# Summing the heads' value-bias rows as columns by TensorE instead of as a row by VectorE, in an fp32 decoder layer

### What is the reference?

```python
c_kv = _lin(hidden_states, W_DKV_w, W_DKV_b)
k = _lin(c_kv, W_UK_w, W_UK_b).reshape(b, s, H, D)
v = _lin(c_kv, W_UV_w, W_UV_b).reshape(b, s, H, D)     # H, D = 16, 128; c_kv has 128 columns
c_q = _lin(hidden_states, W_DQ_w, W_DQ_b)
q = _lin(c_q, W_UQ_w, W_UQ_b).reshape(b, s, H, D)
scores = jnp.einsum('bqhd,bkhd->bhqk', q, k) * scale
probs = jax.nn.softmax(scores, axis=-1)
attn = jnp.einsum('bhqk,bkhd->bqhd', probs, v).reshape(b, s, H * D)
output = _lin(attn, W_O_w, W_O_b)
```

### What does the change do?

The sum is kept as a column vector of four 128-row pieces, `ob_cols` (128 x 4), that begins as W_O_b. The M fold of a head gets four more products on TensorE, each of a 128 x 128 piece of the output weights with the head's value-bias column, into four free columns of the same PSUM bank; VectorE adds these four columns to `ob_cols`. The addition of 128 x 512 is gone. `pack` is loaded anew as soon as TensorE has made the head's last fold. In the last lap VectorE spreads each column over a 128 x 128 tile, and four products with the identity turn them into the same 128 x 512 tile as before.

```diff
-        ob_sum = sb("ob_sum", [P, D], F32, latents)
-        ob_ones = pack[:, 0:P]
+        ob_cols = sb("ob_cols", [P, KD], F32, latents)
+        ob_wide = pack[:, 0:KD * P]
...
-            for dst, src in ((projb, proj_b), (uqb, uq_b), (uvb, uv_b)):
+            for dst, src in ((projb, proj_b), (uqb, uq_b), (uvb, uv_b), (ob_cols, o_b)):
                 sp.dma_start(dst[:], src).then_inc(bias_loaded, 16)
-            sp.wait_ge(ob_zero, 1)
-            sp.dma_start(ob_sum[0:1, :], o_b).then_inc(bias_loaded, 16)
...
-            sp.wait_ge(ob_taken, 1)
+            sp.wait_ge(fold_product, 2)
             load_head(1)
-            sp.wait_ge(ob_taken, 2)
+            sp.wait_ge(fold_product, 4)
             load_head(2)
...
-                sp.wait_ge(ob_taken, 2 * pair + 1)
+                sp.wait_ge(att_product, splits["F", 4, 0] + PER_LAP * (pair - 1))
                 load_head(2 * pair + 1)
...
-                    sp.wait_ge(ob_taken, 2 * pair + 2)
+                    sp.wait_ge(att_product, splits["F", 6, 0] + PER_LAP * (pair - 1))
                     load_head(2 * pair + 2)
...
-            pool.memset(ob_sum[:], 0.0).then_inc(ob_zero, 1)
...
-            def add_head_bias(h):
-                hold(dve, ob_taken, h)
-                dve.scalar_tensor_tensor(ob_sum[:], pack[:, O_WO:O_WO + D], uvb[:, bass.ds(h, 1)], ob_sum[:],
-                                         ALU.mult, ALU.add).then_inc(ob_taken, 1)
-
-            def fold_low_part(kind, j, slot, src):
+            def fold_low_part(kind, h, j, slot, src):
 
                 if kind == "M":
                     dve.tensor_scalar(qb_now[:, j:j + 1], src[:, QC:QC + 1], SCALE, None, ALU.mult)
+                    dve.tensor_tensor(ob_cols[:], ob_cols[:], src[:, QC + 1:QC + 1 + KD], ALU.add)
                     return low(m_sb[:, 1, j, :], src[:, 0:QC], m_sb[:, 0, j, :], SCALE)
...
-                        if (kind, j) in (("M", 0), ("N", 1)):
-                            add_head_bias(2 * (u // LAP + lap + 1) + j)
...
-                        dve.wait_ge(ob_taken, H)
-                        dve.memset(ob_ones, 1.0).then_inc(ob_spread, 1)
+                        for k in range(KD):
+                            op = dve.tensor_copy(ob_wide[:, k * P:(k + 1) * P], ob_cols[:, k:k + 1].to_broadcast([P, P]))
+                        op.then_inc(ob_spread, 1)
...
-                    return pe.matmul(acc[:, QC:QC + 1], pack[:, O_UK:O_UK + KVC], uqb[:, bass.ds(h, 1)],
-                                     start=True, stop=True)
+                    pe.matmul(acc[:, QC:QC + 1], pack[:, O_UK:O_UK + KVC], uqb[:, bass.ds(h, 1)], start=True, stop=True)
+                    for k in range(KD):
+                        op = pe.matmul(acc[:, QC + 1 + k:QC + 2 + k], pack[:, O_WO + k * P:O_WO + (k + 1) * P],
+                                       uvb[:, bass.ds(h, 1)], start=True, stop=True)
+                    return op
...
-                        pe.matmul(bank[4][:], ob_ones, ob_sum[:], start=True, stop=True).then_inc(ob_product, 1)
+                        for k in range(KD):
+                            op = pe.matmul(bank[4][:, k * P:(k + 1) * P], ob_wide[:, k * P:(k + 1) * P], ident[:],
+                                           start=True, stop=True)
+                        op.then_inc(ob_product, 1)
```

More of the change, by code:

```diff
@@ L199, in decoder_kernel @@
         proj_product, proj_high, proj_split = trio("proj")
-        ob_zero = sem("ob_zero")
-        ob_taken = sem("ob_taken")
         ob_spread = sem("ob_spread")
@@ L941, in fold_first @@
                     dve.wait_ge(fold_high, 2 * j + i + 1)
-                    fold_low_part(kind, j, 0, bank[6 + i]).then_inc(fold_split, 1)
-                add_head_bias(j)
+                    fold_low_part(kind, j, j, 0, bank[6 + i]).then_inc(fold_split, 1)
             dve.wait_ge(x_loaded[0], 16)
@@ L977, in iteration @@
                         dve.wait_ge(att_high, split_no("F", u, 0, lap))
-                        fold_low_part(kind, j, (u // LAP + lap + 1) % 2, bank[4]).then_inc(att_split, 1)
-                        if (kind, j) in (("M", 0), ("N", 1)):
-                            add_head_bias(2 * (u // LAP + lap + 1) + j)
+                        fold_low_part(kind, None, j, (u // LAP + lap + 1) % 2, bank[4]).then_inc(att_split, 1)
                     if s == 1 and u == UNITS - LAP:
                         dve.wait_ge(att_split, split_no("F", u - 2, 0, 0))
-                        dve.wait_ge(ob_taken, H)
-                        dve.memset(ob_ones, 1.0).then_inc(ob_spread, 1)
+                        for k in range(KD):
+                            op = dve.tensor_copy(ob_wide[:, k * P:(k + 1) * P], ob_cols[:, k:k + 1].to_broadcast([P, P]))
+                        op.then_inc(ob_spread, 1)
                     if s == 3 and u == UNITS - LAP:
@@ L1532 @@
         "uv_b": columns(g["W_UV_b"]),
-        "o_b": g["W_O_b"].reshape(1, D),
+        "o_b": columns(g["W_O_b"]),
         "ctx_t": tiles(a["ctx_1024"].reshape(B * S, C).T),
```

### What did one profiled run look like?

One profiled execution on the slowest core, in us unless ns is written; L12 is line 12 of the kernel. 1 busy time (PEld: TensorE's weight loads), 2 busy tenths in 40 slices (PEclk: granted clock), 3 DMA queues, 4 the chain that ended last, 5 costly groups with the idle time before them and its releaser, 6 DMA issues.

```text
span 1550.9 us, 24495 instructions
## 1 busy us (share of the span) xinstructions
PE 1466.6 (95%) x7686; PEld 1237.6 (80%) x7687; DVE 896.6 (58%) x1822; ACT 677.6 (44%) x1426; POOL 607.1 (39%) x450
## 2 busy tenths in 40 slices
PE   5989999999999999999999988898999999999996
PEld 4767787887877878878778866778899888888995
DVE  5646666666666666666666667755533232323554
ACT  3345555555555545545555544433323444434221
POOL 0045444444444544545445761102552222331332
PEclk9999999999999999999999998997999999999999
DMA  4000202002002010020010100012452434352453
GB/s 167 16 1 1 85 1 70 16 0 69 15 2 83 0 69 15 0 69 15 8 61 1 35 14 14 1 56 91 163 184 70 160 134 137 124 179 88 147 165 108
DMA packets 39676, 102.19 MB, mean 66 GB/s; under 512 B 5617, under 2 KB 5617, under 8 KB 38226
## 3 DMA queue, kind: packets, MB, share of 16 engines
q1 hardware_dynamic: 24226, 48.54, 9.5%
q0 software_dynamic: 10080, 42.61, 7.8%
q10 hardware_dynamic: 5328, 10.49, 1.8%
HBM read 56.53 MB, written 36.70 MB: 60 GB/s over the span
## 4 chain that ended last, share of the span: by engine, by line
PE 72%; DVE 8%; DMA 7%; ACT 6%; issue 4%; POOL 1%; ACTq 1%; DVEq 0%; POOLq 0%; SPq 0%
PE bank L270 20%; PE bank L271 20%; PE bank L272 20%; PE bank L1311 6%; DMA picked<-sorted_rows,choice_row 3%; DMA rows<-sorted_rows 3%; DVE qT L906 2%; PE bank L1444 1%; ACT qT L740 1%; PE bank L1239 1%; PE bank L1408 1%; ACT probs L735 1%; PE bank L1235 1%; DVE xnT L903 1%; PE bank L1461 1%
## 5 line engine op out<-in xcount | busy, mean ns | idle before, releaser
L601 POOL TENSOR_SCALAR probs<-probs,rowinv 128x512 f32<-128x512 f32 x256 | 401.3, 1567 | 430.7 <-DVE rowinv L955 428.8
L688 ACT ACTIVATE pT<-bank 128x512 fp32r<-128x512 f32 x272 | 162.6, 598 | 363.5 <-PE bank L1311 354.3
L903 DVE SCALAR_TENSOR_TENSOR pT<-bank,pT 128x512 fp32r<-128x512 f32 x272 | 186.3, 685 | 62.0 <-ACT pT L688 62.0
L966 DVE TENSOR_REDUCE negmax<-bank 128x1 f32<-128x512 f32 x256 | 174.4, 681 | 59.0 <-PE bank L272 58.7
L735 ACT ACTIVATE probs<-bank,negmax 128x512 f32<-128x512 f32 x256 | 175.8, 687 | 37.3 <-DVE negmax L966 37.3
L270 PE MATMUL bank<-ew,xT 128*128 128x352 f32 (+1 forms) x544 | 181.8, 334 | 1.8 <-DVE xT L903 1.5
L272 PE MATMUL bank<-ew,xT 128*128 128x352 f32 (+1 forms) x544 | 175.9, 323 | 0.0
L271 PE MATMUL bank<-ew,xT 128*128 128x352 f32 (+1 forms) x544 | 175.6, 323 | 0.0
L1311 PEld LDWEIGHTS bank<-ident,probs 128*128 128x128 f32 x1024 | 126.8, 140 | 34.7 <-issue 0.2
L1311 PE MATMUL bank<-ident,probs 128*128 128x128 f32 x1024 | 153.0, 271 | 0.0
L637 POOL TENSOR_TENSOR ew<-ew_raw,ew 128x1408 f32 (+5 forms) x29 | 65.1, 2270 | 191.4 <-ACT ew L688 191.4
(11 more groups left out here) (197 smaller groups left out, 3089.4 us busy)
## 6 DMA issues: line engine op xcount, KB each, us to landing
sorted_rows<-zero_rows SPq DMA_DIRECT2D x56, 256.0 KB, 3.6
ew_raw<-gate_up_w POOLq DMA_DIRECT2D x10, 1408.0 KB, 6.2
pack<-heads_w SPq DMA_DIRECT2D x16, 576.0 KB, 4.0
rows<-sorted_rows SPq DMA_DIRECT2D x36, 256.0 KB, 2.7
sorted_rows<-y_out ACTq DMA_DIRECT2D x36, 256.0 KB, 2.0
rows<-xn SPq DMA_DIRECT2D x32, 256.0 KB, 2.5
ew_raw<-down_w POOLq DMA_DIRECT2D x20, 256.0 KB, 6.6
resid<-x SPq DMA_DIRECT2D x4, 1024.0 KB, 10.8
```

What stands on the lines that cost most here:

```text
L601: pool.tensor_scalar(probs[:, s, :], probs[:, s, :], rowinv[:, n % 8:n % 8 + 1], None, ALU.mult).then_inc(probs_ready, 1)
L688: return act.activation(dst, src, ACT.Copy, scale=scale)
L903: return dve.scalar_tensor_tensor(dst, src, scale, f32(hi), ALU.mult, ALU.subtract)
L966: dve.tensor_reduce(negmax[:, n % 8:n % 8 + 1], bank[s % 2][:], AX.X, ALU.max, negate=True).then_inc(negmax_ready, 1)
```

### How long did it take before?

| | before |
|---|---|
| time, median of 3 runs | 1554.13 us (1552.94 to 1554.28) |
| profiled execution | 1552.94 us, its span 1550.9 us |
| TensorE products, busy | 1466.6 us (95%) |
| TensorE weight loads, busy | 1237.6 us (80%) |
| VectorE, busy | 896.6 us (58%) |
| ScalarE, busy | 677.6 us (44%) |
| GpSimd, busy | 607.1 us (39%) |
| granted TensorE clock, mean | 0.982 |

### What was expected?

TensorE was taken to bound the attention stage; 12.5 us (14 heads) + 1.8 (two start-up heads) - 0.3 (closing product) - 0.5 (start-up return) = 13.5 us more, giving 1567.6 us, range 1563.0 to 1570.5.

### Faster or slower?

Slower: a run takes 0.87% more time than it did.

The changed kernel takes 1567.97 us, the median of four runs (1565.16 to 1571.18), against 1554.20 us of the kernel before (1552.94 to 1556.79, four runs). The ratio is 1.0087, with a 95% interval of 1.0063 to 1.0109: 13.8 us slower between the medians, 0.9%, and clear of the scatter of the runs.

What follows compares the result with a forecast made beforehand.

Steps and rivals of the forecast that it cites:

- main step: Attention stage: TensorE bounds it, so four added single-column products per head add 12.5 us over 14 heads.
- small terms: Start-up folds add 1.8 us; the closing product saves 0.3 us; freed VectorE time in the start-up may return 0.5 us.
- The two heads folded in the start-up: Start-up, where TensorE also goes straight on to projections: their added products cost up to 1.8 us.
- TensorE bounds the attention stage: Attention stage: TensorE is busy 198.04 of 200.00 us and waits only for short stretches before the folds.
- A single-column product costs what a full one costs: M fold: a single-column product of two passes costs 0.22 us; eight more passes cost 0.89 us a head.
- 12.5 us for 14 heads: Attention stage: eight more TensorE passes a head, at 0.89 us, in the 14 heads folded there.
- the load sets the pace: M fold: the weight load sets a pass's time, 0.111 us, although only one column moves.
- The addition was off the path: VectorE in attention: removing 742 ns per head, 11.9 us in all, takes nothing off the path that sets the end.
- a return at 0.5 us: Start-up, where TensorE does wait for VectorE: freed VectorE time may return 0.5 us.
- The closing product: At the end: two passes, now 1.2 us or so, become eight of 0.111 us, 0.3 us less.

### Why was the prediction right in its main step, and where its small terms were off?

**What made the kernel slower.** The four single-column products that each head gained on TensorE, eight passes of 0.111 us, are the cause. With them alone added to the kernel before, and the 742 ns addition of VectorE left in, a lap of two heads went from 103.07 to 104.87 us. In the changed kernel a lap takes 104.71 us, 0.82 us a head more than before, and the 14 heads folded during attention make 11.5 of the 13.8 us. The whole times say the same, 1568.4 us with the products alone and 1568.0 us with the change, against 1554 to 1556 us before; that they agree so closely is in part chance, as in the traces the first of the two lost 2.7 us more in the start-up and had it back behind the attention stage, where its clock fell less (0.94 against 0.91 from 850 to 1100 us). The two heads folded in the start-up cost 1.79 us, but of this most was hidden in the profiled pair, as told below.

**TensorE bounds the attention stage: right.** Of the 200 us from 300 to 500 us it was busy 198.04 us before and 198.17 us after, and from 150 to 820 us it waited only ahead of folds, 6.5 us in all before and 6.1 us after. What is put on such an engine is added to the time, and what is taken off another isn't subtracted.

**A single-column product costs what a full one costs: right.** The prediction took 0.22 us for a product of two passes from the one single-column product that the fold already had, between the start of its load and that of the next one. In the profile after, eight more loads begin at 690.95 us and the load behind them at 691.84 us, 0.111 us each. Sixteen columns moved through each product instead of one left that at 0.89 us for eight passes. The sum had 12.5 us for 14 heads at this price; 11.5 us were measured, as a head gained about 0.08 us from what was taken away. That the load sets the pace, as the prediction said, holds only in part: four products with loads 32 columns wide, added to the change, took 0.34 us for their eight passes instead of 0.89 us, and cost 0.44 us a head in all with what they delayed. The Trainium skill, "TensorE: Matmul & The Clock Gate", section "LDWEIGHTS (loading the stationary operand)", gives a load's time as its columns divided by 1.2, in ns. For 128 columns that is an estimate of 107 ns, with which the 111 ns of this trace agree; for 32 columns it is 27 ns, and the trace has 43 ns a pass.

**The addition was off the path: right but for a crumb.** On VectorE, sixteen times 742 ns became sixteen times 148 ns. The kernel that kept the addition beside the new products needed 0.16 us more for a lap, 1.1 us over seven laps, where the addition itself takes 1.48 us a lap. The prediction put a return at 0.5 us and in the start-up. There it didn't come: about 57 us into the two traces the same VectorE instruction starts 2.19 us later after the change, 0.40 us of it from a later beginning of all work and 1.79 us from the two folds.

**The closing product was mis-sized.** At the end the change replaces one product of two passes, which spread the finished sum, by four. The prediction counted 0.3 us less for eight passes of 128 columns than for two of 512. From its first load to the load of the group of products behind the next one it took 1.44 us before (822.57 to 824.01) and 1.47 us after (834.84 to 836.31). Before, and then after:

```profile
822.57 0.30 PEld L1335 LDWEIGHTS bank<-ob_sum,pack 128*128 128x128 f32 x2 [0.44 <-DVE qT L906]
...
824.01 0.19 PEld L270 LDWEIGHTS bank<-n_sb,mixT 128*128 128x128 f32 x1
```

```profile
834.84 0.97 PEld L1328 LDWEIGHTS bank<-ident,pack 128*128 128x128 f32 x8 [0.43 <-DVE qT L901]
...
836.31 0.19 PEld L268 LDWEIGHTS bank<-n_sb,mixT 128*128 128x128 f32 x1
```

So nothing was gained. The end of the 512-column product had overlapped with the loads behind it, and its busy time of two times some 0.6 us wasn't its price.

**What the sum didn't have: the clock.** The clock granted to the kernel before fell for some microseconds in the start-up where that of the changed one didn't, and so part of the start-up's loss wasn't seen in this pair of profiles. The stretch from 50 to 60 us, before and then after:

```profile
50.00:60.00 10.00, 8.08 (x38) 6.47 (x37) 6.61 (x16) 2.75 (x5) 1.01 (x1) 0.83 0.00 0
```

```profile
50.00:60.00 10.00, 8.08 (x47) 6.57 (x46) 6.59 (x11) 3.92 (x7) 0.00 (x0) 1.00 0.01 2
```

The busy times are equal, but 38 products were done at a clock of 0.83 and 47 at 1.00. In both, TensorE had stood idle for 1.41 us shortly before. The delay went from 2.19 us ahead of this to 0.7 us behind it. The part behind the last expert tile's copy then took 1.6 us more than before, though the change doesn't touch its code. These two nearly cancel, and the forecast of 1567.6 us came out as near as it did partly by luck; the price a head is what it had reasons for.

**What stays open.** Whether the clock's fall near 56 us always belongs to the kernel before, or came by chance in the execution that was profiled, isn't settled: one trace of each exists, and none of the traces of the five other kernels tried has a fall between 52 and 60 us. Nor is it known why the part behind the last expert tile's copy took 117.7 to 118.2 us in the six kernels with the new products and 116.3 us in the one without. What of a pass is left at no load width at all wasn't measured either.

### What carries over to other kernels?

On an engine that is 99% busy in its stage, count the instructions that a change adds and price each from the nearest one in the trace, start to start of its neighbours: a matrix product with one moved column cost here as much as one with 16 or 128, as each brought a full load of its own, and even with a load a quarter as wide it cost half. Moving work from an engine at two thirds to the one that bounds is a loss even where the work shrinks from 742 ns to a few columns. If such small products must be, sixteen full passes in a row cost 11.6 us more here than the same in two stretches of eight. Where TensorE waits they should cost less, but no run here tried that. And trust the laps of a trace over whole times: two kernels came out 0.4 us apart while single stages of theirs differed by 3 us and more.

### What the hardware did that was not expected

With eight single-column products in one stretch per head, 16 passes behind the fold's own eight, the kernel took 30.4 us more than with four, where 14 us were expected. Behind 8 of the 14 folds of the attention stage the granted clock fell, behind one of them to 0.92 and then 0.65 in two neighbouring stretches of 4 us, a loss of 1.7 us, and to 0.50 (1.2 GHz) in a single microsecond of them. TensorE was recorded busy without a gap from the start of the fold on, and had waited only 0.2 to 0.3 us ahead of it, as it does ahead of the folds of the changed kernel, behind which the clock never fell. The same 16 passes per head in two stretches of eight took 18.8 us more than four products, and the clock stayed at 1.00 from 150 to 850 us. It stayed there also with eight full passes and eight with loads 32 columns wide in one stretch. So here the clock fell to its lower level behind sixteen full passes in one stretch, with no idle time recorded but that wait; what in them brings it down, no run took apart. The Trainium skill, "TensorE: Matmul & The Clock Gate", section "What's actually happening", has the gate set by how busy the engine has recently been; in this trace the engine was recorded as busy throughout, so the recorded busy time didn't give the falls away.

The second surprise is in the start-up. From 24 to 28 us the changed kernel did 19 products and the one that kept the addition beside the new products did 8, with TensorE recorded busy for all 4.00 us and the clock as 1.00 in both. At this place neither the busy time nor the row of the granted clock shows the pace; the distance from start to start does, 0.23 us against 0.43 us.
